# A rebuilt front end for a two-layer gated cross-attention and expert kernel, with slot updates on GpSimd

### Which function is being tuned?

```python
# block 1: 16-head attention of the tokens on ctx (16 x 1500 x 128), masked
dots = where(q_mask & kv_mask, einsum(q, k) * scale, -finfo.max); attn = softmax(dots)
x = x + tanh(g_xattn[0]) * (einsum(attn, v) @ Wout + bout)
# block 2: 16 experts, top 4 of them weighted per token, plus a shared one
x = x + tanh(g_ffn[0]) * (sum_e c_e * (silu(gate) * up) @ w2_e.T + shared)
# block 3: slot attention, 3 iterations; P = ctx, slots = layernorm(x)
k_proj, v_proj = rmsnorm(P) @ Wk.T, rmsnorm(P) @ Wv.T
for _ in range(3):
    scores = einsum(rmsnorm(slots) @ Wq.T, k_proj) * SCALE
    attn = softmax(scores, axis=slots); attn = attn / (attn.sum(keys) + EPS)
    slots = gru_cell(einsum(attn, v_proj), slots)
x = x + tanh(g_xattn[1]) * slots
# block 4: 32 experts, top 2, gelu, limited capacity
```

### What was edited?

The first layer norm now carries steps of the plan in its waits, and the masks are loaded from ScalarE's queue. The first fold stands inside that layer norm, the second one (and MS, now summed by TensorE over the head pairs) ahead of the items. The lists are made right after the plan. Queries are projected for active tiles only, four heads to a bank, 128 columns to a head. GpSimd adds the halves of each context batch once instead of twice, and TensorE takes two matmuls for the key sum. Batches 0 to 7 are used for the mean only; 8 to 15 are loaded, squared and summed between the first 16 items, which are unrolled. The item loop has four buffers and both loads on SyncE's queue. The squares of batches 0 to 7 are taken under the experts of block 2, from the keys of the slot loop, which are now loaded ahead of their transposes. In the slot loop the new slots, their squares and the residual are computed on GpSimd, ahead of its weighing; TensorE sums the squares with a column of ones, and VectorE adds the epsilon. TensorE's queries of the next slots move ahead of the first sum of a unit. The late weights of block 4 share three semaphores in place of six.

```diff
@@ sync
-            load_batch(mctx[0], 0, ld_mctx[0])
             for dst, name in ((wqT, "wqT"), (wkT, "wkT")):
-                sp.dma_start(dst, t[name]).then_inc(ld_attn, 16)
-            load_batch(mctx[1], 1, ld_mctx[1])
+                sp.dma_start(dst, t[name]).then_inc(ld_attn[0], 16)
+            for k in range(KEY_BUFS):
+                load_batch(mctx[k], k, ld_mctx[k])
...
+            for b in range(KEY_BUFS, MEAN_ONLY + 2):
+                load_later(b)
+            sp.wait_ge(items_ok, 2)
...
+            for j in range(FIRST):
+                if j == 2:
+                    sp.wait_ge(fold_mm, 9)
+                blk = block_of(j)
+                load_keysT(blk, j, j % RING)
+                load_rows(blk, j, j % RING)
+                if j in LOAD_AFTER:
+                    load_later(LOAD_AFTER[j])
...
@@ gpsimd
-            with gp.Fori(0, B // KEY_BUFS) as i:
-                for k in range(KEY_BUFS):
...
-                    gp.tensor_tensor(padd[k % 2][:CP, :], padd6[:CP, 0:CC // 4 * 128], padd6[:CP, CC // 4 * 128:], ALU.add).then_inc(key_add3, 1)
+            def key_adds(b):
+                k = b % KEY_BUFS
+                gp.wait_ge(ld_mctx[k], b // KEY_BUFS * 16 + 16)
+                gp.wait_ge(key_sum, b + 1)
+                gp.tensor_tensor(padd6[b % 2][:CP, :], mctx[k][:CP, 0:CC // 2 * 128], mctx[k][:CP, CC // 2 * 128:], ALU.add).then_inc(key_add, 1)
+
+            for b in range(MEAN_ONLY):
+                key_adds(b)
...
+            for j in range(FIRST):
+                item_queries(j + AHEAD, (j + AHEAD) % RING, (j + AHEAD) // RING * 32 + 32)
+                if j in SQUARES_AT:
+                    key_adds(SQUARES_AT[j])
...
+            def slot_squares(x, p):
+
+                if not isinstance(x, int) or x >= 2:
+                    gp.wait_ge(q_proj, x - 1)
+                gp.wait_ge(sl_ok, x + 1)
+                gp.tensor_tensor(slot_sq[:, p % 2, 0:QS], slots_x[:, p, :], slots_x[:, p, :], ALU.mult).then_inc(q_ss, 1)
+
+            def slots_new(v_, p, dst):
+
+                gp.wait_ge(gru_n, v_ + 1)
+                gp.tensor_tensor(dn, slots_x[:, p, :], nt, ALU.subtract).then_inc(gru_new, 1)
+                gp.tensor_scalar(zt, zt, 0.5, 0.5, ALU.mult, ALU.add).then_inc(gru_new, 1)
+                gp.wait_ge(gru_new, v_ * 3 + 2)
+                gp.tensor_tensor(dn, zt, dn, ALU.mult).then_inc(gru_new, 1)
+                gp.wait_ge(gru_new, v_ * 3 + 3)
+                return gp.tensor_tensor(dst, dn, nt, ALU.add)
...
             def phase(g, c, v_):
                 p = c % TWO
+                old = (c - 2) % TWO
+                if cell_ends(g, c):
+                    if leaves(c):
+                        finish(v_ - 2, g - (c < 2), old)
+                    else:
+                        slots_new(v_ - 2, old, slots_x[:, old, :]).then_inc(sl_ok, 1)
...
+                if renews(g, c):
+                    slot_squares(v_ + 2, old)
                 weights(g, p, v_, 0)
@@ scalar
+                if j < HALVES:
+                    act.wait_ge(ld_keys[j // 4], 32)
+                    act.wait_ge(key_ss, B - MEAN_ONLY + j + 1)
+                    act.activation(msq0[j % 2][:CP, :, :], keys[:, j // 2, half_batch(j), 0:D], ACT.Square).then_inc(key_sq, 1)
...
-            def slot_sums(x, a):
-                act.wait_ge(q_proj, x + 1)
-                act.activation(slot_sq[:QS, a, :], ps[:QS, 7 - a, 128:256], ACT.Square, accum_out=ss[:, a:a + 1]).then_inc(q_ss, 1)
@@ vector
+            ln(0, plan_counts, plan_places)
...
+            for j in range(FIRST):
+                block_maximum(j + AHEAD, j % 2)
+                if j in SUMS_AT:
+                    key_squares(SUMS_AT[j])
+                accumulate(j)
+                if j == 2:
+                    keep_scales()
...
+                if 1 <= j <= HALVES:
+                    v.wait_ge(key_sq, B - MEAN_ONLY + j)
+                    v.tensor_reduce(sumsq[:, (j - 1) // 2, half_batch(j - 1)], msq0[(j - 1) % 2][:CP, :, :], AX.X, ALU.add).then_inc(key_ss, 1)
...
-                if cell_ends(g, c):
-                    if leaves(c):
-                        finish(v_ - 2, g - (c < 2), old)
-                    else:
-                        gru_slots_new(v_ - 2, old, slots_x[:, old, :]).then_inc(sl_ok, 1)
...
+            def slot_sums(x, a):
+                v.wait_ge(q_proj, x + 1)
+                v.tensor_tensor(ss[:, a:a + 1], ps[:QS, 7 - a, 128:129], eps_sum[:, :], ALU.add).then_inc(q_eps, 1)
@@ tensor
+            def key_sums(b):
+                pe.wait_ge(key_add, b + 1)
+                for c in range(2):
+                    mm = pe.matmul(ps[:B, SUM_BANK, 0:CC // 4 * 128], key_sel[:, b, :], padd6[b % 2][:CP, c * CC // 4 * 128:(c + 1) * CC // 4 * 128],
+                                   start=(b == 0 and c == 0), stop=(b == B - 1 and c == 1), skip_group_check=True)
+                mm.then_inc(key_sum, 1)
...
+            def head_queries(i, tile):
                 for q in range(4):
+                    pe.wait_ge(qa_ev, i * 4 + (q + 3))
...
+                    for m in range(4):
+                        mm = pe.matmul(ps[:, q % 2, m * 128:(m + 1) * 128], G[:, 4 * q + m, :],
+                                       by_tile(xln[:, :])[:, tile, :, :], start=True, stop=True)
+                    mm.then_inc(qa_mm, 1)
...
+            lists([(2, 2, 1, lambda b: lists_w[:, b, 3:4])])
+            pe.wait_ge(plan, PLAN_LISTS)
+            lists([(4, 0, ITEMS, lambda b: lists_w[:, b, 0:1]), (3, 0, ITEMS, lambda b: lists_w[:, b, 2:3]),
+                   (5, 0, ITEMS, lambda b: lists_w[:, b, 1:2]), (6, 0, ITEMS, lambda b: first_w[:, b, :])])
             pe.wait_ge(ln_out, 2)
...
+            for b in range(2, 5):
+                key_sums(b)
+            head_queries(0, TILES - 1)
+            for b in range(5, 7):
+                key_sums(b)
...
+            with pe.Fori(1, tiles) as i:
+                head_queries(i, bass.ds(pe.snap(TILES - 1 - i), 1))
+            key_sums(MEAN_ONLY - 1)
...
+            for j in range(FIRST):
+                item(j, j % RING, j // RING * 32, j // RING * 16)
+                if j in SUMS_AT:
+                    key_sums(SUMS_AT[j])
...
-                by_columns(ps[:, bank, 0:256], slots_x[:, p, :], GI[:, :, :].rearrange("p a d -> p (a d)")).then_inc(q_proj, 1)
+                by_columns(ps[:, bank, 0:128], slots_x[:, p, :], GI[:, 0, :], skip_group_check=True)
+                pe.wait_ge(q_ss, x + 1)
+                by_columns(ps[:, bank, 128:129], slot_sq[:, p % 2, 0:QS], ones[:, 0:1], skip_group_check=True).then_inc(q_proj, 1)
```

More of the change, by code:

```diff
@@ L32 @@
 AHEAD = 2
+RING = 4
+FIRST = 16
+MEAN_ONLY = 8
+SQUARES_AT = {2 * k: MEAN_ONLY + k for k in range(B - MEAN_ONLY)}
+SUMS_AT = {2 * k + 1: MEAN_ONLY + k for k in range(B - MEAN_ONLY)}
+LOAD_AFTER = {0: 10, 1: 11, 5: 12, 7: 13, 9: 14, 11: 15}
+FOLD_BANK = ((4, 5, 6, 3), (4, 5, 6, 3))
+ALL_BANK = 0
+SUM_BANK = 7
+HALVES = 2 * MEAN_ONLY
 E0, F0, TOP0, ROUTE = 16, 64, 4, 2.5
@@ L203, in build_program @@
         msq = [msq2[:, k * CC * 128:(k + 1) * CC * 128] for k in range(2)]
-        padd6 = carve(CC // 2 * 128)
-        padd = [carve(CC // 4 * 128, "work") for _ in range(2)]
+        padd6 = [carve(CC // 2 * 128, w) for w in ("region", "work")]
         item_bt = carve(ITEMS + AHEAD).bitcast(I32)
@@ L219, in build_program @@
         l_block = carve(ITEMS + AHEAD, "early_rest")
-        mask_row = [carve(96, "work").bitcast(U8) for _ in range(2)]
+        spare = wqT.rearrange("p h i -> p (h i)")
+        mask_row = [carve(96, "work").bitcast(U8) for _ in range(2)] + [spare[:, k * 96:(k + 1) * 96].bitcast(U8) for k in range(2)]
         mask_b = [carve(188, "work").bitcast(BF16) for _ in range(2)]
@@ L227, in build_program @@
         ictx = [carve(KC * 128, w).rearrange("p (c d) -> p c d", c=KC) for w in ("region", "early_rest")]
-        ictxT = [carve(KN, "work") for _ in range(2)]
+        ictx += [w.rearrange("p h i -> p (h i)")[:, 0:KC * 128].rearrange("p (c d) -> p c d", c=KC) for w in (wkT, wvT)]
+        ictxT = [carve(KN, "work") for _ in range(2)] + [wo.rearrange("p h i -> p (h i)")[:, k * KN:(k + 1) * KN] for k in range(2)]
         used["early"] = 0
@@ L232, in build_program @@
         w2p = carve(PAIRS * 128, "early").rearrange("p (e d) -> p e d", e=PAIRS)
+        msq0 = [early_rest[:, k * CH * 128:(k + 1) * CH * 128].rearrange("p (c d) -> p c d", c=CH) for k in range(2)]
         pair_sel = carve(PAIRS * 64, "early").bitcast(BF16).rearrange("p (e d) -> p e d", e=PAIRS)
@@ L257, in build_program @@
         qT = qT_all.rearrange("p (a s) -> p a s", a=TWO)
-        Un, rt, zt, nt, tmp = (carve(QS, "work") for _ in range(5))
+        Un, rt, zt, nt, tmp, dn = (carve(QS, "work") for _ in range(6))
         Pn = carve(128, "work")
@@ L283, in build_program @@
         ld_x = sem("ld_x")
-        ld_attn = sem("ld_attn")
+        ld_attn = [sem(f"ld_attn{f}") for f in range(2)]
```

(184 more changed lines are left out.)

375 lines of the change are left out of this document (178 added, 197 removed).

### What does the profiler show before the change?

One profiled execution on the slowest core, in us unless ns is written; L12 is line 12 of the kernel. 1 busy time (PEld: TensorE's weight loads), 2 busy tenths in 40 slices (PEclk: granted clock), 3 DMA queues, 4 the chain that ended last, 5 costly groups with the idle time before them and its releaser, 6 DMA issues.

```text
span 567.2 us, 17702 instructions
## 1 busy us (share of the span) xinstructions
PE 479.8 (85%) x6484; PEld 364.5 (64%) x6484; DVE 358.0 (63%) x1029; ACT 321.6 (57%) x959; POOL 210.8 (37%) x366
## 2 busy tenths in 40 slices
PE   4894988999796999879999998999998588489980
PEld 2531225566573454458999987899997458479980
DVE  0789964677627354458889888788888544023333
ACT  2564763555411122379999999899999240033330
POOL 8293862222420000034555445445544203602331
PEclk9996996999797799999999999999999988879996
DMA  8762643444149970600000498000000596120013
GB/s 333 251 222 97 209 165 101 136 138 141 48 160 418 356 93 1 259 40 2 4 3 17 185 365 319 4 4 3 0 0 3 200 426 283 50 78 21 26 31 106
DMA packets 30566, 75.17 MB, mean 133 GB/s; under 512 B 6669, under 2 KB 22078, under 8 KB 29486
## 3 DMA queue, kind: packets, MB, share of 16 engines
q1 hardware_dynamic: 26062, 62.47, 32.1%
q0 software_dynamic: 1424, 7.81, 3.7%
q10 hardware_dynamic: 3024, 4.13, 2.2%
HBM read 69.85 MB, written 4.54 MB: 131 GB/s over the span
## 4 chain that ended last, share of the span: by engine, by line
PE 39%; ACT 20%; DVE 18%; issue 8%; POOL 7%; DMA 5%; ACTq 1%; POOLq 1%; DVEq 0%; SPq 0%
ACT work L864 14%; PE ps L1561 5%; PE ps L1762 4%; PE ps L1469 4%; PE ps L1776 3%; PE ps L1595 3%; DVE ps L1200 2%; POOL xe_scratch L751 2%; PE ps L1423 2%; POOL rq L696 2%; PE ps L1616 2%; PE ps L1541 2%; DMA region<-in_ctx_blk 2%; PE ps L1644 2%; ACT work L881 2%
## 5 line engine op out<-in xcount | busy, mean ns | idle before, releaser
L864 ACT ACTIVATE work<-ps,nb,rkey 125x56 f32<-125x56 f32 x576 | 179.6, 514 | 4.6 <-DVE nb L1208 4.4
L1630 PEld LDWEIGHTS ps<-work,region 128*61 128x61 f32 (+1 forms) x2304 | 75.2, 136 | 8.2 <-issue 5.0
L1630 PE MATMUL ps<-work,region 128*61 128x56 f32 (+1 forms) x2304 | 76.3, 221 | 4.1 <-ACT work L864 3.7
L1644 PE MATMUL ps<-region,work 125*64 125x129 f32 x1152 | 73.5, 274 | 3.2 <-POOL work L715 1.9
L715 POOL TENSOR_TENSOR work<-work,rs 125x336 f32<-125x336 f32 x96 | 70.6, 756 | 3.8
L1644 PEld LDWEIGHTS ps<-region,work 125*64 125x64 f32 x1152 | 64.8, 136 | 4.6 <-POOL work L715 2.6
L1217 DVE TENSOR_REDUCE sm<-work 125x6 f32<-125x336 f32 x96 | 45.5, 492 | 17.5 <-ACT work L864 17.5
L1200 DVE TENSOR_REDUCE ps<-ps 125x6 f32<-125x336 f32 x96 | 44.4, 504 | 0.8 <-PE ps L1630 0.7
L1616 PE MATMUL ps<-GI,work 112*64 112x112 f32 (+3 forms) x288 | 34.7, 309 | 5.8 <-DVE work L1264 3.1
L708 POOL TENSOR_TENSOR rs<-rs,rkey 125x12 f32<-125x12 f32 x48 | 10.3, 215 | 75.7 <-DVE rs L1226 75.7
L1469 PE MATMUL ps<-xln,folded 128*128 128x448 f32 x64 | 29.9, 592 | 10.0 <-ACT region L791 10.0
(11 more groups left out here) (303 smaller groups left out, 999.2 us busy)
## 6 DMA issues: line engine op xcount, KB each, us to landing
region<-in_ctx_wide SPq DMA_DIRECT2D x16, 774.0 KB, 7.0
early_w<-in_ctx SPq DMA_DIRECT2D x16, 768.0 KB, 4.3
region<-in_w SPq DMA_DIRECT2D x6, 2048.0 KB, 19.8
region<-in_ctxT SPq DMA_DIRECT2D x16, 750.0 KB, 9.2
work<-in_ctxT_blk SPq DMA_DIRECT2D x22, 187.5 KB
early_w<-in_w POOLq DMA_DIRECT2D x1, 4096.0 KB, 12.4
region<-in_ctx_blk ACTq DMA_DIRECT2D x11, 192.0 KB, 2.8
early_w<-in_ctx_blk ACTq DMA_DIRECT2D x10, 192.0 KB, 2.5
```

The lines of the kernel that those rows point to most:

```text
L864: i = act.activation(shares_of(p, a, h)[:, c, :], ps[:CP, 2 + 2 * h + a, c * S:(c + 1) * S], ACT.Exp, bias=nb[:, a, q:q + 1], scale=rkey[: ...
L1630: mm = pe.matmul(ps[r0:r1, 2 + 2 * h + a, c * S:(c + 1) * S], keysT[:, s, c0 + r0:c0 + r1], qT[:, p, a * S:(a + 1) * S], start=True, stop= ...
L1644: mm = pe.matmul(ps[i * COL:(i + 1) * COL, bank, 0:KW], A[:CP, p % 2, i, h, c * S:c * S + COL], keys[:, 2 * p + i, h * CH + c, :], start=( ...
```

### How fast was the old version?

| what | before |
|---|---|
| time, median of 3 (lowest to highest) | 568.03 us (567.38 to 568.72) |
| the profiled execution's own time | 568.96 us |
| its span | 567.2 us |
| TensorE busy in the span | 479.8 us (85%) |
| VectorE busy | 358.0 us (63%) |
| ScalarE busy | 321.6 us (57%) |
| GpSimd busy | 210.8 us (37%) |
| mean granted TensorE clock | 0.936 of full |
| moved by DMA | 75.17 MB |

### Faster or slower?

Run time went down by 1.7%.

| what | before | after |
|---|---|---|
| time, median of 4 (lowest to highest) | 568.38 us (567.38 to 569.48) | 560.05 us (558.97 to 561.00) |
| ratio after to before, 95% interval | | 0.9828 [0.9806, 0.9851] |
| span of the profiled execution | 567.2 us | 557.8 us |
| TensorE / VectorE busy | 479.8 / 358.0 us | 475.9 / 334.1 us |
| ScalarE / GpSimd busy | 321.6 / 210.8 us | 303.5 / 238.6 us |

What follows compares the result with a forecast made beforehand. The prediction took the late plan to bound the front end, VectorE's work the items, and full ScalarE and TensorE the slot loop. It summed 568 - 19 - 5 + 1 = 545 us, range 530 to 558.

Steps and rivals of the forecast that it cites:

- The front end: Start to first item scores, 83.9 us before: plan ready at about 40 us, items from 64 us, 19 us earlier.
- The item stage: Items, 83.9 to 150.6 us: moved work gives VectorE 61 us before any latency; 66 us expected, no gain.
- The waits for context rows: In the items: some of their time is waits for context rows, which four buffers remove; no separate size given.
- The slot loop: 190 us from 240: ScalarE loses 9 us of slot squares, but GpSimd updates before weighing, TensorE is full; 5 us gain.
- The danger named: Slot loop: GpSimd's updates delay weighing by 1.2 us in 24 units, 29 us, ending about 579 us; chance of slower 0.05.
- The experts: Experts' steps: half a reduce, 0.9 us, fits VectorE's idle 1.17 us of a 2.45 us step; about +1 us.

### Why the kernel gained 8 us and not 23

**Main cause.** The front end brought the item loop forward by 25.1 us, and the item stage then gave back 21.3 us (68.4 to 89.7 us). It gave them back because the squares and key sums of eight context batches were placed between the items, whose steps form a serial chain over TensorE, VectorE and ScalarE. With squares, reduces, halves' adds and key sums left out there, and the loads of the batches kept, the stage fell by 17.3 us and the kernel took 543.5 us in place of 560.05. Per pair of items the scores came 7.8 us apart with both kinds of work, 6.6 us without squares and their reduces, 6.5 us without key sums and adds, 5.0 us with neither. The clock is no rival: its mean granted value was 0.91 of full in the item stage before and 0.92 after.

**The item stage: the step that failed.** The prediction said 66 us, no gain, because the moved work brings VectorE to 61 us. The 61 us were right (62.34 measured), but a busy sum is a lower bound, and the stage needed 89.7 us. What was missed is position. ScalarE's square, 1.4 to 1.5 us, stands ahead of the copy that the item's update waits for; TensorE's key sum, 1.39 us, stands between one item's update and the next item's scores. The program fixes the order of each engine, so such a piece delays the chain by nearly its full length (1.2 and 1.3 us of a pair, as the two kernels with one kind left out show) although each engine has idle time elsewhere. Leaving out six of eight squares alone, with their reduces kept, shortened the stage by 3.9 us in a single execution. One more wait comes with the key sums: GpSimd waits for the last of them before it loads the weights of block 2 and prepares the next item, and TensorE stands still for 3.1 us. No run takes this wait out alone.

**The waits for context rows.** They were to go with four buffers, and they did. In the chain before, five waits for context rows held 14.3 us of the item stage, and the chain of the changed kernel has none. This is one of the five:

```profile
101.05 3.22 DMA region<-in_ctx_blk
```

With key work and its loads left out, a pair took 5.0 us in a clean stretch, 2.5 us an item, against 2.8 before. The prediction had no term for mask rows. With the work between the items gone but the batch loads kept, a mask row of 375 bytes landed 4.50 us after its issue behind a load of 768 KB on the same queue; with the batch loads left out as well, the row at this place still took 3.25 us. A later one took 5.82 us with these loads and 6.25 us without, 2 us behind the weights of block 2 on another queue. Leaving out the loads brought the kernel from 543.5 to 539.31 us, of which less than half lies in the item stage. The Trainium skill, page "DMA: Bandwidth & Descriptors", section "Queues, rings and completion order", says that each DMA engine takes up the descriptors of one ring in order; the fall from 4.50 to 3.25 us fits that, while the cause of the rest of these landings stays open. Even without all this work and its loads the stage was 70.7 us, 2.3 us longer than before, with both waits for mask rows and the late scales in it.

**The front end.** Forecast were 19 us, from a plan ready at 40 us and items from 64 us. The items began at 58.8 us, 25.1 us earlier. Up to the end of the lists, at 35.9 us and not about 40, three sizes were off. The first layer norm ended at 27.0 us, not 23, behind four plan steps of 3.27 us in all. The plan's steps from `firstc` took 3.8 us where 12.4 were counted. The lists took 5.2 us, not 3.5. In the kernel before, GpSimd adds halves nearly without a break during these steps, and eight of them, of 0.65 to 1.87 us, end within 0.1 us of the end of a GpSimd add; here are one such add, the step beside it, and the same step of the changed kernel, where GpSimd's last add ends at 27.61 us:

```profile
36.47 1.82 POOL L639 TENSOR_TENSOR region<-early_w 125x768 f32<-125x768 f32 x1
36.45 1.87 DVE L1022 TENSOR_SCALAR lastc<-lastc,rowsum 112x4 f32<-112x4 f32 x1
28.07 0.23 DVE L1120 TENSOR_SCALAR lastc<-lastc,rowsum 112x4 f32<-112x4 f32 x1
```

Some 1.1 of the 12.4 us are steps that the changed kernel takes earlier. From the lists to the items it took 22.9 us, where the sum had 24.4; a key sum took 1.39 us instead of 1.5.

**The slot loop.** Forecast were 5 us; measured 4.8, of which 3.7 came back when the loop alone was returned to its old form (the kernel then took 563.75 us against 560.05). The last 1.1 us have no cause shown. The mechanism was right: ScalarE loses the slot square, and TensorE, as full as expected, becomes the whole chain of a unit. The danger named, that GpSimd's slot updates delay the weighing by 1.2 us in each of 24 units, didn't show in the steady stretches: GpSimd went from 92.67 us busy in 190 us to 129.33 us in 180 us without entering the chain of a unit there. It showed in two places: from 323.4 to 329.6 us and from 428.4 to 434.6 us, near the middle and at the end of the loop, updates and weighing on GpSimd are the chain, and TensorE stands idle for 0.3 and 2.2 us.

**The experts.** Forecast was a loss of 1 us; the stage got 1.4 us shorter. The half reduce (0.94 us) fitted VectorE's idle time, which fell from 1.17 to 0.31 us a step; a step stayed at 2.44 us. The 1.4 us did not come from the reduces: the first step took 4.46 us before, at a mean granted clock of 0.56 of full (mostly the lower level, 1.2 GHz), and 3.16 us now at 0.79; the steps behind it ran at the upper level, 2.4 GHz, in both. So the expected loss did not come, and the small gain came with the clock.

**The sum.** Forecast: -19, 0, -5, +1, that is 545 us with 530 to 558. Measured by stage: -25.1, +21.3, -4.8, -1.4 and +0.5 elsewhere, in the profiled executions. With the item stage as forecast the other terms would have given 538 us, an estimate from these differences; the item stage put the kernel 2 us beyond the high end.

### What carries over to other kernels?

Work moved into a loop that is bound by a chain over several engines can cost nearly its whole duration wherever it stands ahead of a link on its own engine, even if that engine is half idle. Find the place in each engine's order where it idles by the timeline, and count per iteration, not per stage. In block 2 the same kind of work was free: TensorE alone was the chain there, and the reduce ended 0.31 us before VectorE's next product could start. And when the work between the steps is taken out, look at the small loads next: here rows of 375 bytes became waits of 3 to 6 us.

### What did the runs show of the hardware?

- An add of GpSimd on SBUF held up some operations of VectorE until it ended: a product of 128 x 1 took 1.79 us beside an add of 1.81 us and 0.15 us without it, and in the changed kernel an update of `l_run`, 128 x 1, took 1.80 us beside such an add. It doesn't hold up all: in the kernel before, a reduce of 112 x 6 and scalar operations of 112 x 1 took 0.14 to 0.21 us in the middle of adds. The Trainium skill, page "SBUF — State Buffer", section "SBUF: two separate sides", describes this as an exclusive lock on a shared port pair, held for the whole instruction, which a VectorE operation with two SBUF inputs also needs; the held product and update, with two inputs, and the free reduce, with one, agree with that.
- Small operations in a chain can pay for it many times: in the kernel before, eight plan steps that end with a GpSimd add took 0.65 to 1.87 us each, and the chain of steps took 12.4 us against 3.8 us in the changed kernel. No run took away the adds alone there.
- A mask row of 375 bytes, issued 1.8 us behind a load of 768 KB on the same queue, took 4.50 us to land, and 3.25 us without that load.
